# Attention on one Trainium2 core: four PSUM banks for the scores and three for the ring of maxima and sums, in place of three and four

## The edit

The scores' tile `ps_s` gets four banks, the ring `ps_m` three; the sum stays seven, beside one bank for `ps_o`. All waits that are written in terms of SB and MB follow, and VectorE's `scratch` has three slices in place of four.

```diff
 ROWS = 3 * HD
 RING = 5
-SB, MB = 3, 4
+SB, MB = 4, 3
 TPC = CH // P
```

## The computation

```python
q = apply_rope(q, 0)
k = apply_rope(k, 0)
k = jnp.repeat(k, GROUP, axis=1)
v = jnp.repeat(v, GROUP, axis=1)
scores = jnp.einsum('bhqd,bhkd->bhqk', q, k) / math.sqrt(HEAD_DIM)
scores = jnp.where(causal[None, None, :, :], scores, jnp.float32(-1e+20))
attn = jax.nn.softmax(scores, axis=-1)
out = jnp.einsum('bhqk,bhkd->bhqd', attn, v)
...
x = _layernorm(x + _L0_attn_ref(x, ...), axis=-1)
x = _layernorm(x + _L0_ffn_ref(x, ...), axis=-1)
```

## Baseline

| | before |
|---|---|
| time, median of 3 runs | 3398.03 us (3396.88 to 3398.95) |
| profiled execution, its own time | 3398.17 us |
| its span | 3396.4 us |
| mean granted TensorE clock | 0.975 |
| TensorE matmul busy | 3242.1 us, 95% |
| VectorE busy | 2283.5 us, 67% |
| GpSimd busy | 2089.7 us, 62% |
| ScalarE busy | 1600.4 us, 47% |

### One profiled run, no edit

One profiled execution on the slowest core, in us unless ns is written; L12 is line 12 of the kernel. 1 busy time (PEld: TensorE's weight loads), 2 busy tenths in 40 slices (PEclk: granted clock), 3 DMA queues, 4 the chain that ended last, 5 costly groups with the idle time before them and its releaser, 6 DMA issues. The chain is left out here.

```text
span 3396.4 us, 51287 instructions
## 1 busy us (share of the span) xinstructions
PE 3242.1 (95%) x18618; PEld 1952.6 (57%) x18618; DVE 2283.5 (67%) x4771; ACT 1600.4 (47%) x3022; POOL 2089.7 (62%) x1463
## 2 busy tenths in 40 slices
PE   6999997999999999999999999999999799996995
PEld 5888886555555555555555555555554588873442
DVE  3323223988888888888888888888885365653885
ACT  2111110366656656656656656665666122215873
POOL 2444433377777777777777777777777555541775
PEclk9999998799999999999999999999999899998997
DMA  4444344202102101101111111110100343424231
GB/s 156 125 149 123 113 133 125 82 17 64 48 19 63 51 24 55 51 28 50 51 39 39 51 45 32 51 52 27 51 30 20 124 130 129 152 75 149 100 124 75
DMA packets 157787, 256.64 MB, mean 76 GB/s; under 512 B 45824, under 2 KB 54272, under 8 KB 155744
## 3 DMA queue, kind: packets, MB, share of 16 engines
q1 hardware_dynamic: 145888, 215.61, 20.6%
q0 software_dynamic: 11648, 37.76, 3.4%
HBM read 153.70 MB, written 98.57 MB: 74 GB/s over the span
## 5 line engine op out<-in xcount | busy, mean ns | idle before, releaser
L593 ACT ACTIVATE probs<-ps_s 128x512 f32<-128x512 f32 (+3 forms) x2560 | 1193.5, 542 | 788.9 <-PE ps_s L752 628.1
L643 POOL TENSOR_TENSOR pairs<-probs 128x1024 f32<-128x1024 f32 (+2 forms) x640 | 1230.9, 1944 | 426.1 <-ACT probs L593 375.0
L671 DVE TENSOR_REDUCE part_max<-ps_m 128x1 f32<-128x512 f32 x1536 | 999.9, 684 | 90.0 <-PE ps_m L742 89.9
L752 PE MATMUL ps_s<-q_st,k_st 98*128 98x512 f32 (+3 forms) x2560 | 984.9, 397 | 7.6 <-ACT probs L593 6.1
L742 PE MATMUL ps_m<-k_st,q_st 96*128 96x512 f32 (+3 forms) x2560 | 912.0, 380 | 24.8 <-DMA ident<-identity 22.4
L752 PEld LDWEIGHTS ps_s<-q_st,k_st 98*128 98x128 f32 x2560 | 481.6, 189 | 557.2 <-ACT probs L593 263.8
L763 PE MATMUL ps_o<-probs,v_st 128*32 128x512 f32 (+3 forms) x5120 | 600.1, 541 | 0.6 <-POOL probs L627 0.5
L667 DVE CUSTOM_DVE_ANT_0 scratch<-ps_m,causal 128x128 f32<-128x128 f32 (+3 forms) x1024 | 483.3, 483 | 133.6 <-PE ps_m L742 131.0
L742 PEld LDWEIGHTS ps_m<-k_st,q_st 96*128 96x128 f32 x2560 | 492.1, 194 | 116.5 <-DVE part_max L671 26.2
L251 DVE SCALAR_TENSOR_TENSOR prod<-ps_qk,bqk,trig 128x512 f32<-128x512 f32 x160 | 109.0, 744 | 296.0 <-POOL halves L217 161.5
L772 PE MATMUL ps_m<-pairs,ones 128*32 128x512 f32 (+1 forms) x2560 | 306.0, 550 | 1.0 <-POOL pairs L643 1.0
(11 more groups left out here) (98 smaller groups left out, 3414.8 us busy)
## 6 DMA issues: line engine op xcount, KB each, us to landing
qk_halves<-halves SPq DMA_DIRECT2D x160, 256.0 KB
q_st<-qk_halves SPq DMA_DIRECT2D x64, 512.0 KB, 4.8
x_in<-x_chunks SPq DMA_DIRECT2D x8, 2048.0 KB, 11.4
q_st<-qk_halves SPq DMA_DIRECT2D x64, 256.0 KB, 3.3
att_o<-o_sb SPq DMA_DIRECT2D x64, 256.0 KB, 2.3
x<-z SPq DMA_DIRECT2D x32, 512.0 KB, 5.8
x<-x SPq DMA_DIRECT2D x32, 512.0 KB, 7.1
att<-att_o SPq DMA_DIRECT2D x7, 2048.0 KB, 8.3
```

Of the source, the lines that this page charges most:

```text
L593: act.activation(probs[:, x % RING, j, off:CH], ps_s[:, n % SB, off:CH], ACT.Exp, scale=HD ** -0.5).then_inc(exp_done, 1)
L643: pool.tensor_tensor(pairs[:, x // 2 % 2, heads, off:CH], probs[:, (x - 1) % RING, heads, off:CH], probs[:, x % RING, heads, off:CH], ALU. ...
L671: dve.tensor_reduce(part_max[:, j, t, g:g + 1], ps_m[:, bank, 0:w], AX.X, ALU.max).then_inc(m_used, 1)
L752: pe.matmul(ps_s[:, n % SB, off:CH], k_st[0:ROWS + 2, p % 2, kt * P:(kt + 1) * P], q_st[0:ROWS + 2, c, j, off:CH], start=True, stop=True). ...
```

## Timing with the edit

The edit cost 2.0% of the run time.

| | before | after |
|---|---|---|
| time, median | 3398.49 us, 4 runs | 3466.99 us (3465.60 to 3469.64), 4 runs |
| ratio, 95% interval | | 1.0203 (1.0191 to 1.0215) |
| span of the profiled execution | 3396.4 us | 3463.9 us |
| mean granted clock | 0.975 | 0.977 |

What follows compares the result with a forecast made beforehand. The prediction took TensorE to bound attention: 3398 + 112 + 10 - 30 = about 3490 us, lowered to 3485 because stalls may partly run in VectorE's pauses. The range was 3405 to 3565 us, with chance 0.82 of slower by over 0.2%.

Steps and rivals of the forecast that it cites:

- TensorE sets the pace, and a hold on it lengthens the stage: In attention TensorE, busy 599.6 of 600 us and working in order, sets the pace; whatever holds its instructions lengthens the stage.
- The hold in a step with five tiles for the maxima, 0.30 us: In the step at 1605.16, three ring banks delay the fourth load about 0.23 us and the fifth 0.07 us more.
- 0.35 us for each of the 320 steps that may hold a sums product, 112 us, and 10 us for the others: Ring holds over attention: 0.35 us in each of 320 steps with sums, 0.03 us in each of the other 320.
- the steps without sums have fewer than four tiles: Steps with sums get 5 or 6 maxima tiles, those without fewer than 4; a full step has 6144 columns, the mean 4352.
- 30 us back from the fourth score bank: Where ScalarE is late, as behind GpSimd's pair sums, about 100 waits in the stage get 0.3 us each back.
- The way to the other side, 3360 us, by holds that fall into pauses of TensorE unseen in the trace: Ring holds hidden, and score bank lets TensorE run ahead, 0.2 us in one step of three; faster by over 0.2%: 0.13.
- the 5 us taken off: From about 3490 to 3485 us, as stalls may partly run in VectorE's pauses and shift later work less.

## Afterwards

### Why the prediction was right in direction and 18 us too high

The main cause is shown: in each step of attention TensorE writes four score tiles for the softmax into `ps_s` and, among them, some more for the row maxima into the ring `ps_m`. With three banks in the ring its fourth and fifth tile for the maxima must wait until VectorE has read the first and second. With the ring cut to three and the score banks left at three the kernel took 3483.44 us against 3398.28, so the ring costs 85.2 us. Reading half the columns in VectorE's maxima, all else as changed, took the kernel to 3381.16 us; with the old split of the banks and the same halving it took 3369.62 us. So the difference between the splits shrank from 68.5 to 11.5 us: most of the ring's cost is VectorE's time per tile. What stayed, about 26 us by the traces, lies in the steps with seven or nine tiles (17.6 us) and in the opening ahead of the first step (8.8 us); why the opening then pays was not tried.

**TensorE sets the pace, and a hold on it lengthens the stage.** Right. Between 1000 and 1600 us it has 0.4 us idle before and 3.4 us after, at the full clock in both; it issued 3858 matmuls before and 3712 after.

**The hold in a step with five tiles for the maxima, 0.30 us.** The mechanism was right. I read it off one step of the trace before: VectorE done with the first bank at 1606.62, the fourth weight load at 1606.39. In that same step the fifth load came 0.35 us later, but the values' load behind it only 0.22 us later, because 0.12 us of the hold went into idle time that had stood there before (0.37 to 0.25 us), and the step became 0.23 us longer (4.05 to 4.28). Over all 141 such steps the change cost 41.8 us, 0.30 us each. That this is the 0.30 us that I had read off is in part luck: I took no such recovery into account.

**0.35 us for each of the 320 steps that may hold a sums product, 112 us, and 10 us for the others.** This is the term that was mis-sized most. Steps with sums do get more of these tiles, but only 201 of the 320 have five or more. Those lost 71.9 us, 0.36 us each, so the price per step was right and the count was not. The 93 steps with four lost 0.08 us each (7.3 us), those with fewer or none lost nothing in the changed kernel. With the ring alone changed, all steps lost 86.1 us by the trace (82.2 us in the steps with sums, 3.9 us in the others), where I had 122 us. How many tiles each step gets could have been counted from the kernel's own text; I took the full steps for all. I also said that the steps without sums have fewer than four tiles, but 137 of the 320 have four; and the mean number of columns beside a step is 4403 by the kernel's own rule, not 4352, which changes nothing here.

**30 us back from the fourth score bank.** It gave 16.5 us, the difference between the runs with three and three and with four and three banks. My reason, ScalarE held up by GpSimd's pair sums, isn't where most of it came from: by the starts of the steps, which give 19.1 us in all, 9.0 us lie in the last 19 steps, which have no maxima left to compute. There four scores stand back to back, and with three banks the fourth one's weight load waited 0.74 us for ScalarE. Another 7.7 us lie in the steps with two or three tiles for the maxima, and none in those with five or more. Steps in which, or in the one before which, ScalarE had waited for GpSimd make up only 1.4 us of the 19.1.

**The way to the other side, 3360 us, by holds that fall into pauses of TensorE unseen in the trace.** It happened for a part of the holds only. With the ring alone shortened, the waits of the ring's weight loads for VectorE's maxima grew by 114.3 us (38.2 to 152.5 us), and the steps by 86.1 us; the idle time ahead of the values' loads fell by 28.4 us (171.4 to 143.0 us).

Together: 122 - 30 = 92 us less the 5 us taken off gave 3485 us; measured are 85 - 16.5 = 68.5 us. The number is nearer than its terms: the cost was put 36 us too high and the gain 13.5 us too high, and these two errors partly cancelled, which is luck.

The Trainium skill, "Perfetto Trace Analysis", section "Matmuls", says that independent groups of matmuls should rotate through different PSUM banks so that the reading of one overlaps the next group's matmuls. The runs agree and add a number: three banks rotate as well, but where TensorE starts five tiles 0.23 to 0.47 us apart and VectorE takes 0.55 to 0.69 us for each, one bank fewer costs 0.30 us of TensorE per step.

Two forecasts behind the prediction missed as well. Placing the tiles from the fifth on behind the values product took the ring's price out of the steps with five tiles (4.194 us with four and three banks, 4.222 us with three and four) and brought the two splits to 3469.37 and 3466.47 us, but it cost 68 us in itself, and I had expected it to give most of the loss back. Reading half the columns did not bring the two splits fully together, as steps with seven or nine tiles still cost more with three banks (4.668 against 4.218 us and 4.956 against 4.230 us).

### What to carry to other kernels

Here the depth that the ring of PSUM banks needed was set by how many tiles its writer puts out in one step and by the reader's time per bank, not by their means over the stage: VectorE was busy 488 of the 600 us studied, and one bank fewer still cost 85 us. Of the steps with sums, those with four tiles became 0.08 us longer in the changed kernel and those with five 0.30 us. Count the steps by the number of their tiles before multiplying a hold seen in one of them. The scores needed the spare bank less: it gave 16.5 us, and of the 19.1 us that the two traces show for it 16.7 us lie in the steps with at most three other tiles among the scores.

### What the runs showed of the hardware

- A paced TensorE looks busy: after the change its busy time rose by 62.4 us with the same 18618 matmuls, and its idle time by little. The idle time before the weight loads of the ring's tiles (116.5 to 244.2 us) and the number of matmuls in 600 us (3858 to 3712) showed the hold. The Trainium skill, "Perfetto Trace Analysis", section "Optimization Strategy", says that the same gap coming back on the engine that should be saturated can mean too few buffers; this trace agrees, with 334 such gaps before these weight loads, 105.6 us in all, behind one of the two lines of VectorE's maxima (99 gaps and 26.2 us before the change). They stand in the profile's row for the loads and not in that for the matmuls.
- A lone tile for the maxima (float32r in the kernel's text, 96 rows) between the two float32 groups of 32 columns (values and sums) cost 0.57 us, against about 0.24 us among others of its kind, in the step looked at. With three and four banks the kernel took 3466.47 us against 3398.28 when the tiles from the fifth on stood there, in some 200 steps. That is 68 us, not far below the 85 us of the ring's bank. What in TensorE makes the turn dear was not tried.
